# A cross-network recommender tower: layer 0 by field over all partitions, a warmed TensorE, and a reordered second round

**Profile.** The page is one execution under the profiler, slowest core; times in us unless marked ns, Lnnn a source line. Parts: engine busy times, 40 slices in busy tenths (PEclk is TensorE's granted clock), DMA queues, the critical chain, the costliest instruction groups (busy, mean ns, idle before and its releaser), DMA issues.

```text
span 522.3 us, 5137 instructions
## 1 busy us (share of the span) xinstructions
PE 476.2 (91%) x1664; PEld 301.6 (58%) x1664; DVE 438.4 (84%) x412; ACT 260.1 (50%) x316; POOL 403.5 (77%) x241
## 2 busy tenths in 40 slices
PE   0047799999999999999999999999999999999996
PEld 0014456656656657665656667565657667566664
DVE  0329798998989898989989898989999898987991
ACT  0113626456365556555463656545563646445541
POOL 5776369898989899897989898897989682755740
PEclk9997999999999999999999999999999999999999
DMA  7599976575758686675658584876568594260000
GB/s 274 143 322 334 337 199 234 154 240 200 222 189 211 245 225 235 152 296 157 211 215 228 190 267 183 204 265 158 209 193 228 190 275 166 80 240 3 0 2 0
DMA packets 33965, 102.86 MB, mean 197 GB/s; under 512 B 6257, under 2 KB 18801, under 8 KB 23570
## 3 DMA queue, kind: packets, MB, share of 16 engines
q1 hardware_dynamic: 29842, 101.47, 60.4%
q0 software_dynamic: 4096, 1.06, 1.8%
HBM read 97.26 MB, written 5.24 MB: 196 GB/s over the span
## 4 chain that ended last, share of the span: by engine, by line
PE 66%; POOL 3%; DVE 1%; ACT 1%; issue 1%; DVEq 0%; ACTq 0%
PE y L564 30%; PE y L576 11%; PE y L557 11%; PE y L558 10%; POOL zl L364 2%; DVE z L469 1%; PE top L615 1%; PE top L593 1%; POOL xg L357 1%; PE top L609 1%; PE top L590 1%; PE y L582 0%; ACT zh L387 0%; PE top L628 0%; ACT keep L403 0%
## 5 line engine op out<-in xcount | busy, mean ns | idle before, releaser
L364 POOL TENSOR_TENSOR zl<-z,zh 128x1024 fp32r<-128x1024 f32 x108 | 258.5, 2397 | 77.3 <-ACT zh L387 76.0
L564 PE MATMUL y<-z,w_whole 128*128 128x512 f32 x512 | 244.0, 605 | 32.5 <-DVE z L469 31.8
L469 DVE TENSOR_TENSOR z<-xb,h 128x1024 f32<-128x1024 f32 x209 | 246.8, 1214 | 7.0 <-ACT h L410 6.1
L387 ACT ACTIVATE zh<-z 128x1024 fp32r<-128x1024 f32 x113 | 119.6, 1059 | 138.4 <-DVE z L469 132.2
L357 POOL DMA_INDIRECT xg<-in_table,idx x128 | 144.5, 1129 | 26.5 <-issue 24.5
L564 PEld LDWEIGHTS y<-z,w_whole 128*128 128x128 f32 x512 | 97.9, 193 | 113.8 <-issue 102.4
L557 PE MATMUL y<-zh,w_hi 128*128 128x512 f32 x320 | 135.0, 422 | 6.6 <-ACT zh L387 3.8
L576 PE MATMUL y<-zl,w_hi 128*128 128x512 f32 x320 | 129.5, 494 | 2.8 <-POOL zl L364 2.8
L558 PE MATMUL y<-zh,w_lo 128*128 128x512 f32 x320 | 125.9, 393 | 0.0
L576 PEld LDWEIGHTS y<-zl,w_hi 128*128 128x128 f32 x320 | 60.1, 189 | 49.0 <-issue 37.8
L483 DVE TENSOR_TENSOR zl<-z_psum,zh 128x1024 fp32r<-128x1024 f32 x47 | 57.5, 1223 | 31.2 <-ACT zh L387 31.1
(11 more groups left out here) (45 smaller groups left out, 108.3 us busy)
## 6 DMA issues: line engine op xcount, KB each, us to landing
xb<-xx SPq DMA_DIRECT2D x64, 1024.0 KB, 5.8
xs<-xx SPq DMA_DIRECT2D x64, 256.0 KB, 6.5
xy<-xx SPq DMA_DIRECT2D x16, 512.0 KB, 4.3
xx<-xg SPq DMA_DIRECT2D x32, 128.0 KB
xg<-in_table,idx POOLq DMA_INDIRECT x128, 4.5
z<-in_w_split SPq DMA_DIRECT2D x1, 1280.0 KB, 7.3
wt<-in_wt SPq DMA_DIRECT2D x2, 512.0 KB, 8.9
xx<-xg SPq DMA_DIRECT2D x32, 32.0 KB
```

The lines of the kernel that those rows point to most:

```text
L364: pool.tensor_tensor(zl_of(layer, t, g), z_of(layer, t, g), zh_of(layer, t, g).bitcast(F32), ALU.subtract).then_inc(s_zl_pool, 1)
L387: act.activation(zh_of(layer, t, g), z_of(layer, t, g), ACT.Copy).then_inc(s_zh, 1)
L469: dve.tensor_tensor(z_of(layer, t, g), many, one.unsqueeze(1).broadcast_to([P, GC, N]), ALU.mult).then_inc(s_z, 1)
L564: step = pe.matmul(acc, w_whole[:, n, j, :], zs[:, j, :], start=opens and j == 0, stop=ends and j == GC - 1)
```

**Timings so far.**

| what | before |
|---|---|
| median of 3 runs | 526.23 us (525.67 to 527.03) |
| the profiled execution | 524.15 us, span 522.3 us |
| TensorE busy | 476.2 us (91%) |
| VectorE busy | 438.4 us (84%) |
| GpSimd busy | 403.5 us (77%) |
| ScalarE busy | 260.1 us (50%) |
| DMA | 102.86 MB, mean 197 GB/s |

**Computes.**

```python
e = jnp.stack([tbl_0[ids[:, 0]], ..., tbl_31[ids[:, 31]]], axis=1)     # 512 x 32 x 16
x0 = h = x
for i in range(n_layers):                                              # 3 layers, 128 outputs each
    B, F, E = x0.shape
    G = h.shape[1]                                                     # 32, then 64, 64
    z = (x0[:, :, None, :] * h[:, None, :, :]).reshape(B, F * G, E)
    y = relu(einsum('oc,bce->boe', Ws[i], z) + bs[i][None, :, None])
    if i != n_layers - 1:
        half = y.shape[1] // 2
        x_keep, h = (y[:, :half, :], y[:, half:, :])
    else:
        x_keep, h = (y, y)
    xs.append(x_keep)
z = jnp.sum(jnp.concatenate(xs, axis=1), axis=2)                       # 512 x 256
h = jnp.concatenate([z, dense_ctx], axis=1)
h = jnp.maximum(h @ W_top1 + b_top1, 0.0)
h = jnp.maximum(h @ W_top2 + b_top2, 0.0)
y = h @ W_top3
```

**Patch.** Layer 0 takes its pairs in another layout: partition p holds field i = p // 4 and multiplies it with fields i + 4q + s, q = p % 4. Each group of two chunks is then one load over 128 partitions with its own semaphore, and the field itself (`xy`) is loaded in four copies; its second part has its own semaphore as well. The weights of the rest are laid out to match, with two coefficients per partition. The stores of tile 0 and one of its loads are shared between the queues of SyncE and ScalarE. TensorE multiplies weights with weights into `top`, unused there: four products once tile 0 is stored, three after the rest of tile 0. The rows of tile 2 are loaded ahead of the windows of tile 1, and round 1 uses the common pattern.

```diff
+COPIES = 4
+WARM_PRODUCTS, KEEP_WARM_PRODUCTS = 4, 3
-FIRST_PATTERNS = {0: (1, 1, 1, 1, 0, 0, 1, 1, 1, 1), 1: (1, 1, 1, 0, 0, 2, 1, 2, 1, 2, 1, 2, 1, 2, 1, 2, 2, 2)}
+FIRST_PATTERNS = {0: (1, 1, 1, 1, 0, 0, 1, 1, 1, 1)}
...
+        def store_front(queue, t):
+            queue.dma_start(rows_to(t, 0, (P, P), (32 * N, 2)), both_of(t)).then_inc(s_xx, 16)
+            queue.dma_start(rows_to(t, 64, (P, HALF)), xg[HALF:P, t % X_SLOTS, :]).then_inc(s_xx, 16)
+        def store_back(queue, t):
+            queue.dma_start(rows_to(t, 80, (P, P), (48 * N, 2)), both_of(t)).then_inc(s_xx, 16)
+            queue.dma_start(rows_to(t, 112, (P, HALF)), xg[0:HALF, t % X_SLOTS, :]).then_inc(s_xx, 16)
+        def load_copies(queue, t, which):
+            signal = (s_xs[t % 2][0], s_xrest[t % 2])[which]
+            queue.dma_start(xy[:, t % 2, which, :],
+                            rows_of(t, 16 * which, (N, FIELDS), (0, COPIES), (1, N))).then_inc(signal, 16)
+        def load_others(queue, t, g):
+            queue.dma_start(xs[:, t % 2, GC * g:GC * g + GC, :].rearrange("p c n -> p (c n)"),
+                            rows_of(t, GC * g, (N, FIELDS), (COPIES * N, COPIES), (1, GC * N))
+                            ).then_inc(s_xs[t % 2][g], 16)
...
                 sp.wait_ge(s_xg[t % X_SLOTS], 16 * GATHERS * (t // X_SLOTS + 1))
+                store_front(sp, t)
+                if t:
+                    store_back(sp, t)
...
-                sp.dma_start(xy[:, t % 2, :, :], rows_of(t, 0, (N, P), (16 * N, 2), (1, N))).then_inc(s_xs[t % 2], 16)
-                for q, row in enumerate(SHIFT_ROW):
-                    sp.dma_start(xs[32 * q:32 * q + 32, t % 2, :, :].rearrange("p c n -> p (c n)"),
-                                 rows_of(t, row, (N, 32), (1, L0_CHUNKS * N))).then_inc(s_xs[t % 2], 16)
+                load_copies(sp, t, 0)
+                if t:
+                    load_others(sp, t, 0)
+                load_others(sp, t, 1)
+                load_copies(sp, t, 1)
...
             store_x(2)
+            load_pairs(2)
             for k in range(LOADS):
                 load_windows(1, k)
             for r in range(TILES):
-                if r + 2 < TILES:
-                    load_shifted(r + 2)
+                if 0 < r and r + 2 < TILES:
+                    load_pairs(r + 2)
...
             act.wait_ge(s_dense_weights, 16 * 7)
+            act.wait_ge(s_xg[0], 16 * GATHERS)
+            store_back(act, 0)
+            act.wait_ge(s_xx, 64)
+            load_others(act, 0, 0)
...
-                    dve.wait_ge(s_xs[t % 2], 80 * (t // 2 + 1))
+                    dve.wait_ge(s_xs[t % 2][g], 16 * (2 - g) * (t // 2 + 1))
...
             def multiply_rest(t):
+                dve.wait_ge(s_xrest[t % 2], 16 * (t // 2 + 1))
...
-            for q in (1, 3):
-                rows = slice(32 * q, 32 * q + 32)
-                dve.tensor_tensor(w_rest[rows, :], stage_rest[rows, 0, :], w_rest[rows, :].bitcast(F32),
-                                  ALU.subtract).then_inc(s_w_ready, 1)
+            dve.tensor_scalar(stage_rest[:, 1, :], w_rest[:, :].bitcast(F32), bias[:, 3:4], None,
+                              ALU.mult).then_inc(s_w_ready, 1)
+            dve.wait_ge(s_w_ready, 3)
+            dve.scalar_tensor_tensor(w_rest[:, :], stage_rest[:, 0, :], bias[:, 4:5], stage_rest[:, 1, :],
+                                     ALU.mult, ALU.add).then_inc(s_w_ready, 1)
...
+            def warm_up(count):
+                for _ in range(count):
+                    pe.matmul(top[:, :], w_whole[:, 0, 0, :], w_whole[:, 0:2, :, :].rearrange("p g c n -> p (g c n)"),
+                              start=True, stop=True)
             pe.wait_ge(s_w_ready, 4)
             pe.wait_ge(s_dense_weights, 16 * 7)
+            pe.wait_ge(s_xx, 64)
+            warm_up(WARM_PRODUCTS)
...
                     multiply_rest(t)
+                    if t == 0:
+                        warm_up(KEEP_WARM_PRODUCTS)
```

More of the change, by code:

```diff
@@ L34 @@
 FIELD_OF_ROW = [16 * BLOCKS[r // 16] + r % 16 for r in range(ROWS)]
-SHIFT_ROW = (0, 4, 24, 28)
+COPIES = 4
+WARM_PRODUCTS, KEEP_WARM_PRODUCTS = 4, 3
 Z_SLOTS, ZH_SLOTS, X_SLOTS = 9, 5, 4
@@ L203, in cin_tower @@
         keep2 = sb("keep2", [P, KEEP2_SLOTS, N])
-        bias = sb("bias", [P, 3])
+        bias = sb("bias", [P, 5])
         wt1 = sb("wt1", [P, 2, HID1])
@@ L236, in cin_tower @@
         s_xx = sem("s_xx")
-        s_xs = [sem(f"s_xs{k}") for k in range(2)]
+        s_xrest = [sem(f"s_xrest{k}") for k in range(2)]
+        s_xs = [[sem(f"s_xs{k}_{g}") for g in range(L0_GROUPS)] for k in range(2)]
         s_xb = [[sem(f"s_xb{k}_{g}") for g in range(LOADS)] for k in range(2)]
@@ L277, in zh_of, with rows_to, rows_of, both_of @@
             return zh[:, SPLIT_POS[layer, t, g] % ZH_SLOTS, :, :]
+        def rows_to(t, row, *dims):
+            at = xx[t, row:row + 1, :]
+            return bass.AP(at.tensor, at.offset, [list(d) for d in dims] + [[1, P]])
+        def rows_of(t, row, *dims):
+            at = xx[t, row:row + 1, :]
+            return bass.AP(at.tensor, at.offset, [list(d) for d in dims])
+        def both_of(t):
+            return xg[:, t % X_SLOTS, :].unsqueeze(1).broadcast_to([P, 2, P])
+        def store_front(queue, t):
[12 more added lines that the diff above has]
+                            ).then_inc(s_xs[t % 2][g], 16)
         @block.sync
@@ L281, in store_x, with load_pairs @@
             def store_x(t):
[L282 to L287, removed]
-                sp.wait_ge(s_xg[t % X_SLOTS], 16 * GATHERS * (t // X_SLOTS + 1))
[L290 to L299, removed]
+                sp.wait_ge(s_xg[t % X_SLOTS], 16 * GATHERS * (t // X_SLOTS + 1))
+                store_front(sp, t)
+                if t:
+                    store_back(sp, t)
+            def load_pairs(t):
                 sp.wait_ge(s_xx, 64 * (t + 1))
@@ L329, in _ @@
             store_x(0)
-            load_shifted(0)
+            load_pairs(0)
             load_windows(0, 0)
@@ L334, in _ @@
             load_windows(0, 2)
-            load_shifted(1)
+            load_pairs(1)
             load_windows(0, 3)
             store_x(2)
+            load_pairs(2)
             for k in range(LOADS):
@@ L673 @@
     back = np.zeros((P, L0_CHUNKS, P), np.float32)
+    i, q = p // COPIES, p % COPIES
     for s in range(L0_CHUNKS):
-        i, k = f[p], f[np.array(SHIFT_ROW)[p // 32] + p % 32 + s]
+        k = f[i + COPIES * q + s]
         front[:, s] = w0[i, k]
@@ L678 @@
     rest = np.zeros((P, 2, P), np.float32)
-    for q in range(4):
-        i = np.arange(16)
-        rest[32 * q + i, 0] = w0[i, i + 16]
-        rest[32 * q + i, 1] = w0[i + 16, i]
+    rest[q < 2, 0] = w0[i % 16, i % 16 + 16][q < 2]
+    rest[q < 2, 1] = w0[i % 16 + 16, i % 16][q < 2]
+    take_rounded = np.array([1, -1, 0, 0])[q]
+    take_whole = np.array([0, 1, 0, 0])[q]
     def windows(w, swap):
@@ L699 @@
         "w_whole": give("w_whole", np.stack([w[layer][:, g] for layer, g in WHOLES[L0_GROUPS:]], axis=1)),
-        "bias": give("bias", np.stack([a["L0_rec_b0"], np.concatenate([b1[HALF:], b1[:HALF]]), a["L0_rec_b2"]], axis=1)),
+        "bias": give("bias", np.stack([a["L0_rec_b0"], np.concatenate([b1[HALF:], b1[:HALF]]), a["L0_rec_b2"],
+                                        take_rounded, take_whole], axis=1).astype(np.float32)),
         "wt1": give("wt1", a["W_top1"][:2 * P].reshape(2, P, HID1).transpose(1, 0, 2)),
```

**Predicted.** TensorE, busy 358.54 of 360 us from 120 us on, was the bound, so only the start could gain: 6.3 + 2.8 + 1.6 = 10.7 us, less about 1.2 for half clock: 9.5 us. Predicted 516.7 us, between 512 and 521.5.

**Outcome.** New time over old: 0.9833, so faster.

The changed kernel takes 517.27 us (514.85 to 519.71, 4 runs) against 525.95 us (524.0 to 527.03, 4 runs): 0.9833 of the time before, 95% interval 0.9804 to 0.9862. The profiled execution took 518.59 us, span 516.8 us; the kernel before had 524.15 and 522.3 us.

What follows compares the result with a forecast made beforehand.

Steps and rivals of the forecast that it cites:

- Everything ahead of the saturated stretch lasts: From 120 to 480 us TensorE is busy 358.54 of 360 us; time saved before that should last to the end.
- The start of tile 0: VectorE's first product at 25.5 us, 5 us sooner; layer 1 near 34.5 us instead of 42.01.
- Not all that the start saves survives, because of tile 1's rows: At layer 0 of tile 1, rows come about 3 us late, leaving 6.3 us of the start's 10 us.
- The warm-up's worth: First eight matmul instructions lose 2.8 us less; products in the gap keep the clock up at layer 1, worth 2.4 us.
- Round 1 covers the wait at 63.27 us and the slow clock behind it: Round 1 opens with layer 0 of tile 2, covering wait and half clock: 2.8 + 1.6 us.
- The term for the clock: In round 1, the half clock behind the wait at 63.27 us goes away, worth 1.6 us.
- The term for the wait: In round 1, layer 0 of tile 2 covers the 2.73 us wait at 63.27 us, counted as 2.8 us.
- the way to a slower time that I had named: Rival: earlier loads crowd DMA queues, tile 1's windows late, TensorE stalls in round 1 at half clock; 529 us, chance 0.03.

**Why the prediction came out right, and which term did not.**

**The main cause.** TensorE gets through its start sooner. Take as the landmark the product of layer 0's rest (`zrest` by `w_rest`), which each tile has once. In the profiled executions the changed kernel leads by 5.58 us at that of tile 1, ahead of round 1 (51.00 against 56.58 us), and by 6.96 us at that of tile 3 (92.79 against 99.75 us), from where the lead stays. So 5.58 us came in round 0, and 1.38 us in round 1.

The two parts of the change do not simply add, though. With round 1's order and the loads of tile 2's rows put back, the lead was 3.58 us at tile 1 and 3.47 us at tile 3: round 1 added nothing, and the start stood worse, as the rows of tile 1 came 2.24 us later in that execution. With the warm-up, the second queue and the separate signals for tile 0's rows taken out together, the lead was 2.33 us at tile 1 and 5.22 us at tile 3: 3.25 of the 5.58 us went with them, and with the later start round 1's order brought 2.89 us. These two kernels took 519.30 and 518.63 us. Each is one profiled execution, and the request for tile 1's rows came between 34.24 and 37.08 us in the changed kernel and in five others whose edits do not touch it, so the sizes of the parts are rough. The 2.33 us that were left at tile 1 are not explained: there the first rows were asked for at 20.45 instead of 21.33 us, and the first eight instructions took 5.34 instead of 6.26 us without a warm-up. The layout alone, with round 1 as before, was not run.

The medians fell by 8.68 us, the profiled executions by 5.56 us (524.15 to 518.59). The profiled execution of the kernel before lay 1.80 us below its median, that of the changed kernel 1.32 us above. Why executions of one kernel differ so much stays open.

**Everything ahead of the saturated stretch lasts: right.** TensorE is busy 358.54 of the 360 us from 120 us on, before and after, and the lead is 6.96 us at tile 3 and at tile 15. Only the last layers gave some back: in the changed kernel's profile their products fell to half clock (0.64 us a pair against 0.39 us), and the span is only 5.5 us shorter. The clock fell there also in the kernel without warm-up and early rows of tile 0, but not in the other five variants of the changed kernel, so this is not shown to belong to the change.

**The start of tile 0: right.** I put VectorE's first product at 25.5 us and layer 1 at 34.5 us; they came at 24.97 and 33.94 us (30.38 and 42.01 before). Warmed up, the first eight fp32 instructions took 3.70 us instead of 6.26. I had expected 2.8 us less, from four that take 1.72 us on the chain of waits of the kernel before:

```profile
171.64 1.72 PE y L564 x4
```

With ScalarE's share of stores and loads moved back to SyncE, and all four loads awaited together, the product came at 29.10 us. The rows that it needs had landed at 25.1 us even so, against 24.9 us in the changed kernel, and the last of the four loads at 29.0 us. So the signal per group alone is worth some 3.9 of these 4.1 us, an estimate from the landings: it lets the product start without the last load. The second queue let the load that the product needs be asked for 1.9 us sooner and land 0.2 us sooner, and the last load be asked for 2.0 us sooner and land 2.2 us sooner. The Trainium skill, "DMA: Bandwidth & Descriptors", section "Issuing engines are not separate DMA queues", says that a second issuing engine saves only the time it takes to issue. The trace agrees roughly: the landings gained 0.2 and 2.2 us where the requests gained 1.9 and 2.0 us.

**Not all that the start saves survives, because of tile 1's rows: right.** I expected a gap of about 3 us and a lead of 6.3 us behind it, less 1.2 us for half clock. VectorE waited 2.27 us for these rows until 40.90 us, TensorE 2.29 us, and the clock fell to 0.65 of full speed in the next stretch. The lead fell from 8.07 us at layer 1 to 7.30 us at TensorE's layer 0 of tile 1 (42.27 against 49.57), and to 5.58 us at its rest product (51.00 against 56.58). So 5.1 us were forecast here and 5.58 came.

**The warm-up's worth: small by itself.** Without it the eight instructions took 6.71 us and layer 1 began 2.3 us later, but layer 0 of tile 1 moved by 0.6 us, tile 3 by 0.87 us, and the time was 517.64 us. Most of what it saves is saved ahead of a wait that stays.

**Round 1 covers the wait at 63.27 us and the slow clock behind it, 4.4 us: the step that failed.** The sum had 2.8 us for the wait (2.73 us in its row) and 1.6 us for half clock. From the rest of tile 1 to the rest of tile 3 the changed kernel gained only 1.38 us (41.79 against 43.17). The term for the clock came: TensorE's busy time there fell from 39.77 to 38.20 us, with the granted clock at 1.00 instead of 0.96. The term for the wait did not: TensorE was idle for 3.59 us there, against 3.40 us before. Layer 0 of tile 2 did move ahead of the wait. But its rows went ahead of the windows of tile 1, and SyncE, which issues in the order of its program, stood from 43.36 to 47.63 us until the stores of tile 2 had landed. The windows were asked for at 50.17 instead of 41.90 us, the first of them landed at 58.6 us, the first product with it waited 2.02 us, and TensorE then waited 2.52 us. The forecast had put this wait at nothing. With that one window asked for first, at 44.03 us, TensorE's wait fell to 0.49 us, its idle time between the two landmarks to 1.72 us, and the gain in round 1 rose by 1.64 us; that kernel took 515.55 us (514.79 to 515.78).

This is the way to a slower time that I had named (windows of tile 1 late, TensorE waiting in round 1), in a small form: it cost some 1.6 us of a gain, and the clock stayed at 1.00 behind it. So 4.4 us forecast for round 1 were 1.38; 9.5 us in all were 6.96 at tile 3 of the traces and 8.68 in the medians. That the predicted 516.7 us lies 0.6 us from the measured 517.27 us is in part luck: it is nearer than the traces bear out.

**What stays open.** How much sooner rows of tile 1 would bring: an attempt, with a 1 MB window moved out from between their stores and loads, made them land later (42.81 us), not sooner.

**What to carry to other kernels.**

Time saved ahead of a wait is worth only what the next fixed arrival leaves of it: before summing what a faster start saves, look in the trace for each later load that must land, and for when it is asked for. Where one queue issues everything in order, a load placed behind a wait holds back all loads after it; put a load that is free to go, and that is needed next, ahead of that wait. Put two parts of a change back singly and together: here the lead was 6.96 us, and in one execution each, taking out the start's parts cost 1.74 us of it and round 1's order 3.49 us, so neither removal, nor their sum, is what the change was worth.

**What the runs showed of the hardware.**

TensorE's clock did not fall alike after gaps of about the same length. The changed kernel waited 2.52 us at 61.16 us and ran on at 1.00; the kernel without warm-up waited 2.59 us at 61.91 us and ran at 0.57 in the next stretch. Views of windows, TensorE alone, changed kernel and then no warm-up:

```profile
62.00:66.00 4.00, 4.00 (x15) 1.00 0.94 332
```

```profile
62.00:66.00 4.00, 4.00 (x9) 0.57 0.99 388
```

Unwarmed, the same eight instructions took 6.26, 6.71 and 5.34 us in three kernels. The Trainium skill, "TensorE: Matmul & The Clock Gate", section "Part 1: The HAM clock gate (the "warmup" mystery)", says that the point at which the clock rises differs from run to run of the same kernel. These rows agree as far as they go: they are from three different kernels, one execution each.

A wait for several things can be put down to the wrong one. At 58.70 us the row names TensorE as releaser; with the window earlier the wait was gone, and in the kernel with the third window of tile 0 moved the same wait, until 58.89 us, was put down to the window's load.

From 43.36 to 47.63 us SyncE asked for nothing, as it stood waiting for the stores of tile 2. From 46 to 50 us the DMA share was 0.41 and the rate 99 GB/s, between stretches at 1.00 and 334, and at 0.97 and 323. The engines that move data were not full: what had been asked for earlier ran out, and the next loads were asked for only from 47.63 us on.
